# Preparing the second batch's rows in the last turn of the first, and the routed bias as a 65th row of the lora matrix

### What is the reference?

```python
x = x + _L0_attn_ref(_layernorm(x), ...)      # causal attention with rotary embedding
x = x + _L0_ffn_ref(_layernorm(x), ...)       # x @ kernel + bias
x = x + _L1_attn_ref(_layernorm(x), ...)      # decay attention, below
x = x + _L1_ffn_ref(_layernorm(x), ...)       # routed FFN, below

def _layernorm(x, axis=-1, eps=1e-05):
    m = jnp.mean(x, axis=axis, keepdims=True)
    v = jnp.var(x, axis=axis, keepdims=True)
    return (x - m) / jnp.sqrt(v + eps)

# decay attention: 32 heads of 128, blocks of 32 rows
qkv = jax.nn.silu(hidden_states @ qkv_w.T)
...
intra = jnp.einsum('bhnm,bhmd->bhnd', scores * diag_decay, cv)
inter = jnp.einsum('bhnd,bhde->bhne', cq * q_decay, kv)
kv_next = kv * block_decay + jnp.einsum('bhnd,bhne->bhde', ck * k_decay, cv)
...
xf = attn * rsqrt(mean(attn * attn) + EPS)
return sigmoid(hidden_states @ gate_w.T) * (norm_w * xf) @ out_w.T

# routed FFN: ranks 8, 16, 32, 64; the best one of four is taken
out = jnp.einsum('bsd,od->bso', hidden_states, W) + b
probs = softmax(x @ gate_w.T + gate_b)
routing_weights, selected = top_k(probs, 1)
routing_weights = routing_weights / sum(routing_weights)
lora_outputs = [x @ A[:r].T @ B[:, :r].T for r in RANKS]
return out + selected lora output * routing_weights
```

### What does the change do?

For batch 0, the loop on PE, ACT and DVE now runs 15 turns, and a second copy of the turn's code follows with `turn_rows` true; batch 1 keeps a loop of 16. SP and POOL keep 16 turns in both. In the copy DVE makes batch 1's row scales ahead of ("v", 0), and ACT takes their root at ("split", "o", 0). In place of ("split", "h0", 2) ACT normalises the eight row tiles of batch 1 (from the upper half of X into the lower half), copies the high parts, and does that split between the tiles 3 and 4. PE transposes a tile behind every ("project", t), into the ps_a banks, and DVE takes the low part behind every addition into acc. `normalize_transposed` is gone. The DMA of batch 1's rows waits for ("p", "h1", 5) instead of ("p", "h1", 3). In the routed FFN the bias is loaded into a 65th row of lb_T, POOL sets the 65th row of lora_T to one, and the lora product adds the bias; the 16 additions on POOL and the waits for them are gone.

```diff
-                    wait_product(sp, last, ("p", "h1", 3))
+                    wait_product(sp, last, ("p", "h1", 5))
...
-                if b:
-                    n_scalar(act)
-                with act.Fori(TURNS * b, TURNS * (b + 1)) as it:
+                def normalize_z(z):
+
+                    _, _, scaled, rstd, offset = next_rows
+                    act.wait_ge(scaled, 1)
+                    act.wait_ge(sems.x_back, 16)
+                    nc.scalar.activation(X[:, z, :], X[:, C + z, :], ACT.Identity, bias=offset[:, z:z + 1],
+                                         scale=rstd[:, z:z + 1]).then_inc(sems.z_normed, 1)
+
+                def high_z(z):
+                    act.wait_ge(sems.z_turned, z + 1)
+                    nc.scalar.copy(xT_hi[:, :, z * P:(z + 1) * P], z_banks[z]).then_inc(sems.z_hi, 1)
+
+                def turn(it, turn_rows):
                     for event in ORDER:
                         kind = event[0]
+                        if turn_rows and event == ("split", "o", 0):
+                            next_rows[1](act)
+                        if turn_rows and event == ("split", "h0", 2):
+                            for z in range(C + 3):
+                                if z == 4:
+                                    split_high(it, event)
+                                if z < C:
+                                    normalize_z(z)
+                                if z >= 3:
+                                    high_z(z - 3)
+                            continue
...
+                with act.Fori(TURNS * b, DONE - LAST) as it:
+                    turn(it, False)
+                if LAST:
+                    turn(DONE - 1, True)
...
+                def low_z(z):
+                    dve.wait_ge(sems.z_hi, z + 1)
+                    dve.tensor_tensor(xT_lo[:, :, z * P:(z + 1) * P], z_banks[z], xT_hi[:, :, z * P:(z + 1) * P],
+                                      ALU.subtract).then_inc(sems.z_lo, 1)
...
+                        if turn_rows and event == ("v", 0):
+                            next_rows[0](dve)
...
+                            if turn_rows:
+                                low_z(t)
...
+                def turn_z(z):
+                    pe.wait_ge(sems.z_normed, z + 1)
+                    if z >= NA:
+                        pe.wait_ge(sems.z_lo, z - NA + 1)
+                    else:
+                        pe.wait_ge(sems.a_read[z], a_reads(DONE - 1, LA - NA + z))
+                    for c in range(KC):
+                        mm = pe.transpose(ps_a[z % NA][:, chunk(c)], X[:, z, c * P:(c + 1) * P], ident_f[:, :])
+                    mm.then_inc(sems.z_turned, 1)
...
+                            if h and turn_rows:
+                                turn_z(t)
...
+                if b:
+                    pe.wait_ge(sems.z_lo, C)
...
-        lb_T = core.sb("ffn1_lb_T", [MAX_R, DIM])
-        bias = core.sb("ffn1_bias", [P, DIM])
+        lb_T = core.sb("ffn1_lb_T", [MAX_R + 1, DIM])
...
-                sp.dma_start(bias[:, :], b_dram.unsqueeze(0).broadcast_to([P, DIM])).then_inc(bias_in, 16)
+                sp.dma_start(lb_T[MAX_R:MAX_R + 1, :], b_dram.unsqueeze(0)).then_inc(bias_in, 16)
...
-                pool.wait_ge(bias_in, 32)
-                for t in range(TILES):
-
-                    pool.wait_ge(normed, t + 1)
-                    nc.gpsimd.tensor_tensor(X[:, t, :], X[:, t, :], bias[:, :], ALU.add).then_inc(biased, 1)
+                nc.gpsimd.memset(lora_T[MAX_R:MAX_R + 1, :, :], 1.0).then_inc(ones_set, 1)
...
-                    dve.wait_ge(biased, t + 1)
```

More of the change, by code:

```diff
@@ L1199, in _ @@
                         transpose_z(z)
[L1202 to L1245, removed]
 class DecayBuffers:
@@ L1269, in __init__ @@
         self.sq = core.sb("l1_sq", [P, 512])
-        self.spare_at = core.places["l1_sq"]
         self.sq_sum = core.sb("l1_sq_sum", [P, SEQ])
@@ L1321 @@
     whole: object
+    z_normed: object
+    z_turned: object
+    z_hi: object
+    z_lo: object
 def decay_semaphores(core):
@@ L1360, in linear_attend @@
         NP_, NA = L1_BANKS
+        LAST = 1 if b < BATCH - 1 else 0
         RMS_STEPS = 6
@@ L1400, in linear_attend @@
         acc, sq, sq_sum, rms = buf.acc, buf.sq, buf.sq_sum, buf.rms[b]
[L1402 to L1405, removed]
+        next_rows = row_scales(core, f"{tag}z", stats_in, slice(C, 2 * C)) if b < BATCH - 1 else None
+        z_banks = [ps_a[z % NA][:, :].rearrange("p (c n) -> p c n", n=P) for z in range(C)]
         def wait_product(eng, it, event):
@@ L1801, in _ @@
                                               ).then_inc(sems.p_read[t % NP_], 1)
+                            if turn_rows:
+                                low_z(t)
+                sums_of_rows()
+                with dve.Fori(TURNS * b, DONE - LAST) as it:
+                    turn(it, False)
+                if LAST:
+                    turn(DONE - 1, True)
                 for n in range(NP_):
@@ L1916, in _ @@
                         mm.then_inc(sems.a_ready, 1)
+                if b:
+                    pe.wait_ge(sems.z_lo, C)
+                with pe.Fori(TURNS * b, DONE - LAST) as it:
+                    turn(it, False)
+                if LAST:
+                    turn(DONE - 1, True)
                 pe.wait_ge(sems.cleared, 3 * b + 2)
@@ L1982, in routed_ffn @@
         added = core.sem("ffn1_added")
-        biased = core.sem("ffn1_biased")
+        ones_set = core.sem("ffn1_ones_set")
         finished = core.sem("ffn1_finished")
@@ L2025, in _ @@
                 act.wait_ge(turned, KC + 2)
-                nc.scalar.copy(lb_T[:, :], ps_lT[0:MAX_R, :]).then_inc(lb_done, 1)
+                nc.scalar.copy(lb_T[0:MAX_R, :], ps_lT[0:MAX_R, :]).then_inc(lb_done, 1)
                 for s in range(-1, TILES + 2):
@@ L2045, in _ @@
                             act.wait_ge(lora_done, t - 1)
-                        nc.scalar.copy(lora_T[:, i, :], ps_lT[0:MAX_R, 0:P]).then_inc(lora_kept, 1)
+                        nc.scalar.copy(lora_T[0:MAX_R, i, :], ps_lT[0:MAX_R, 0:P]).then_inc(lora_kept, 1)
             @block.vector
@@ L2175, in _ @@
                 pe.wait_ge(lb_done, 1)
+                pe.wait_ge(bias_in, 32)
+                pe.wait_ge(ones_set, 1)
                 def turn_lora(t):
```

10 lines of the change are left out of this document (5 added, 5 removed).

### Where does the old version spend its time?

How to read it: one execution, slowest core, us unless ns; L and a number is a source line. 1 busy time by engine, 2 the same in 40 slices (tenths; PEclk the granted TensorE clock), 3 DMA queues, 4 the chain that set the end, 5 groups by cost and what they waited for, 6 DMA issues and landing times. The chain is left out here.

```text
span 3090.1 us, 54423 instructions
## 1 busy us (share of the span) xinstructions
PE 2953.2 (96%) x18200; PEld 2350.5 (76%) x18200; DVE 1598.5 (52%) x2742; ACT 1440.7 (47%) x2510; POOL 1413.1 (46%) x1243
## 2 busy tenths in 40 slices
PE   7799999989999999999999989999999999999958
PEld 6444444358888888888888878888888888888846
DVE  6677777637444444334444446434444443444478
ACT  5266666644444444444444444444444444444421
POOL 5411111122555555555555554554555555455531
PEclk9799999999999999999999998999999999999979
DMA  4411212002111111111111120111111111111121
GB/s 142 120 27 28 40 27 40 15 32 72 45 37 44 44 37 44 48 44 37 44 44 37 44 95 28 46 53 38 39 49 37 37 48 51 37 42 47 52 87 55
DMA packets 102712, 149.58 MB, mean 48 GB/s; under 512 B 24228, under 2 KB 44452, under 8 KB 102376
## 3 DMA queue, kind: packets, MB, share of 16 engines
q1 hardware_dynamic: 102632, 148.52, 16.5%
HBM read 129.74 MB, written 18.35 MB: 48 GB/s over the span
## 5 line engine op out<-in xcount | busy, mean ns | idle before, releaser
L1860 PE MATMUL bank<-l_xC,l_w_T 128*128 128x512 f32 x2304 | 561.9, 393 | 0.0
L1860 PEld LDWEIGHTS bank<-l_xC,l_w_T 128*128 128x128 f32 x2304 | 428.1, 188 | 87.9
L1860 PE MATMUL bank<-l_xT,l_w_T 128*128 128x512 f32 x1728 | 453.2, 401 | 6.5 <-DVE l_gT L1753 6.5
L789 DVE TENSOR_REDUCE att_max<-bank 128x1 f32<-128x640 f32 (+6 forms) x352 | 354.7, 1027 | 107.0 <-PE bank L829 103.4
L752 ACT ACTIVATE att_exp<-bank 128x512 f32<-128x512 f32 x576 | 323.6, 596 | 148.8 <-PE bank L844 142.7
L1753 DVE TENSOR_TENSOR l_kT<-bank,l_qT 128x512 f32<-128x512 f32 x128 | 88.5, 692 | 577.8 <-PE bank L1860 577.8
L1829 PEld LDWEIGHTS bank<-l_v_T,l_xT 128*128 128x128 f32 x3072 | 376.5, 191 | 7.4 <-issue 5.0
L1829 PE MATMUL bank<-l_v_T,l_xT 128*128 128x256 f32 x3072 | 377.8, 285 | 4.4 <-PEq L1013 2.7
L1860 PEld LDWEIGHTS bank<-l_xT,l_w_T 128*128 128x128 f32 x1728 | 310.6, 188 | 69.6 <-DVE l_gT L1753 12.7
L1875 PE MATMUL bank<-l_o_T,l_y_hi 128*128 128x512 f32 x1024 | 324.1, 393 | 0.0
L1595 POOL TENSOR_TENSOR l_qd<-l_qT,l_q_decay 128x1024 f32<-128x1024 f32 x64 | 151.9, 2373 | 372.7 <-ACT l_qT L1658 372.7
(11 more groups left out here) (281 smaller groups left out, 5067.1 us busy)
## 6 DMA issues: line engine op xcount, KB each, us to landing
l_w_raw<-in_L_attn_qkv_w SPq DMA_DIRECT2D x196, 256.0 KB, 2.8
l_w_raw<-in_L_attn_gate_w SPq DMA_DIRECT2D x66, 256.0 KB, 2.7
l_o_raw<-in_L_attn_out_w SPq DMA_DIRECT2D x33, 512.0 KB, 3.5
query_parts<-att_exp SPq DMA_DIRECT2D x48, 128.0 KB
att_QT<-query_parts SPq DMA_DIRECT2D x16, 384.0 KB, 5.5
X<-x_rows SPq DMA_DIRECT2D x3, 2048.0 KB, 13.6
X<-in_L_attn_x SPq DMA_DIRECT2D x4, 1024.0 KB, 11.2
att_QT<-query_parts SPq DMA_DIRECT2D x16, 256.0 KB, 5.5
```

What stands on the lines that cost most here:

```text
L789: dve.tensor_reduce(mx[:, g % 2, heads[0]:heads[-1] + 1, q], columns(slot, q, len(heads), step), AX_X, ALU.max).then_inc(s_read, 1)
L1860: mm = pe.matmul(ps_p[p_bank(event)][:, :], w[:, SLOT[pair], LEFT[i], P * c:P * c + P], quarter(i, x, xc, c), start=(n == 0 and i in (1, 6 ...
```

### How fast was the old version?

| what | us |
|---|---|
| median of 3 runs | 3093.97 |
| smallest and largest | 3090.79, 3095.16 |
| the profiled execution, its own time | 3091.87 |
| its span | 3090.1 |

### What did the forecast say?

PE was taken to bound the decay stage, except at the nearly idle joint between batches, and DVE to pace the FFN; 8.1 + 0.9 + 10.1 = 19.1 us off 3091.87 gave 3072.8, with the median's 2.1 3075, range 3067 to 3086.

### Did it help?

The kernel now needs 0.64% less time.

The changed kernel takes 3073.19 us (median of four runs, 3070.73 to 3074.59) beside 3092.38 for the kernel before (four runs, 3090.43 to 3095.16): a ratio of 0.9936, 95% interval 0.9919 to 0.9954. The profiled execution took 3073.01 us, 18.86 less than the one before. The forecast was 3075, for the profiled execution 3072.8.

A forecast was written before the change was run, and what follows sets the result against it.

The forecast's parts named there:

- The longer last turn: Batch 0's end: 16.8 us of normalisation go, the last turn grows by 8.7, batch 1 starts at 1858.5; gain 8.1 us.
- The order of ACT as the reason: Last turn: the cast waiting for POOL delays tile 4 to 1843.6, so PE waits for additions until 1846.3 and 1847.6.
- The clock in the longer turn: Rival: the clock falls while PE waits in the last turn; joint gives only 1.7 us, total 3081; chance 0.13.
- The first v products: Batch 1's start: 13.28 us instead of 14.14, as at batch 0's start; gain 0.9, ends 0 and 2.5.
- The table loads: Last turn, ACT: two loads of 1.28 us for the root fit with slack 1.5 us; cost nothing.
- The row scales: Last turn's start: some eleven DVE operations of 0.2 us, hidden behind eight v products of 11.68 us.
- The copied code: Last turn's second copy on PE, ACT and DVE: by the skill's account of instruction fetch, no dearer than the loop.
- The slower rival: Last turn: the copied code's instructions come late, ten waits of 2.74 us lose 25.3 us; 3102, chance 0.03.
- The FFN: Routed FFN: without POOL's bias addition 13 row tiles save 0.78 us each; gain 10.1, ends 7.0 and 14.3.
- The price of PE's own row tile: Routed FFN: PE's own work per row tile takes some 5.1 to 5.3 us, just fitting the 5.08 left of 5.86.
- The sum: Whole kernel: 8.1 + 0.9 + 10.1 = 19.1 us gained; 3072.8 profiled, 3075 as median.

The follow-up runs named there:

- both edits: Changed kernel with the cast of h0's sums behind ACT's seventh normalisation and DVE's low parts one addition later: 3071.24 us, ratio 0.993.
- the move of the cast: Changed kernel with the cast of h0's sums behind ACT's seventh normalisation instead of the fourth: 3071.69 us, ratio 0.9932.
- the filled joint: Changed kernel with unused PE products, four ahead of batch 1's sums of squares and seven behind them: 3072.34 us, ratio 0.9934.
- the FFN half alone: Kernel before with only the changed kernel's routed FFN: 3083.84 us, ratio 0.9967.
- the changed kernel's second profile: Changed kernel without further edits, measured again beside the kernel with three moves: 3074.74 us, ratio 0.9943.

### Why was the prediction right?

- **The longer last turn: right, step by step.** Less the 0.43 us of shift, tile 4 is normalised at 1843.5 (forecast 1843.6), ("first", 6) starts at 1846.2 (1846.3), ("first", 7) at 1847.4 (1847.6), the last addition ends at 1853.8 (1854.1), the v product starts at 1858.5 (1858.5). The gain is 8.0, forecast 8.1. That it fits to 0.1 us is partly luck, as errors of 0.1 to 0.3 us cancel: the last addition came earlier, the rms chain took 3.85 instead of 3.72, and the end of the block cost 1858.97 - 1858.10 = 0.87 instead of 0.66. The transposes of a tile were priced too high: a project with them takes 1.13 us (from 1849.67 to 1850.80), without them 0.68, so they cost 0.45 and not 0.59. One wait was not foreseen: 1.43 us at the first transposes, for ACT's first normalisation. By the chain above it costs nothing here, as the later wait would only have been longer; with both edits it is the longest wait that PE still has in the turn, and no run takes it away.
- **The order of ACT as the reason: shown** by the move of the cast, 2.4 us.
- **The clock in the longer turn: the mechanism exists, its price was too high.** The prediction took 6.4 us more if all behind the wait ran at the lower level; in the two profiles of the unfilled joint where it happened ("project", 0) to the v product took 23.08 and 23.39 us, 0.9 to 1.6 more than the 21.84 to 22.18 of the others, since the clock was back after some 3.4 us.
- **The first v products: the number right, the gain not shown.** They take 13.37 us (forecast 13.28), and the run with the filled joint shows what makes them slow. But the 14.14 of the profile before is one draw: in the profile of the FFN half alone, whose joint is the old one, they take 13.04, and with the new joint, unfilled, 13.03 to 13.76. That the change itself gives the 0.8 us is not shown, and that this term came out is luck.

```profile
1867.26 13.04 PE L1829 MATMUL bank<-l_v_T,l_xT 128*128 128x256 f32 x96 [1.68 <-DVE l_xT L1231]
```

- **The table loads: right.** In the last turn ACT's rows are

```profile
1782.30 1.28 ACT L937 ACT_TABLE_LOAD   x1
1783.59 0.21 ACT L937 ACTIVATE rows_tmp_l1a0z<-rows_tmp_l1a0z 128x8 f32<-128x8 f32 x1
1783.71 0.60 ACT L1588 CAST l_o_T<-l_o_raw 128x512 fp32r<-128x512 f32 x1
1784.33 1.28 ACT L1619 ACT_TABLE_LOAD   x1
1785.62 0.98 ACT L1619 ACTIVATE l_v<-bank 128x256 f32<-128x256 f32 x3
```

The root starts 1.29 us after its load's start, the v read likewise, and PE's v products take 11.68 us without a wait. The drain that the Trainium skill adds ("ScalarE: Activation LUTs", section "What ACT_TABLE_LOAD costs", about 1.38 us) is not seen here; the measurement decides.
- **The row scales: hidden, but not of the price named.** The first of them met POOL's work on the weights and took 1.62 us instead of 0.2, a later one 1.23; both end when POOL's operation ends (1779.90 and 1779.86, 1785.70 and 1785.68). The cover of the v products was long enough.
- **The copied code: free.** From the last turn's first v product to its last head's output it is 53.11 us (1777.38 to 1830.49), in the loop before 53.17 (1776.87 to 1830.04). The slower rival is out.
- **The FFN: right in the tile, right in the sum by other parts.** The tile was forecast at 5.08 and is 5.07. The gain was put at 13 tiles of 0.78. In the row of lora products eleven tiles go from 5.86 to 5.07 and a twelfth from 5.19 to 4.19: 9.6; the thirteenth stands in the first tiles and gave 1.3, and the end after the last lora product takes 0.5 us more. 10.4 in all. The 1.3 depends on how the clock comes up at the start of the FFN (last section): from the sums of squares to the first lora product it is 53.8 us before, 52.5 after, and 55.0 in the changed kernel's second profile. The price of PE's own row tile, 5.1 to 5.3, was too high: without its wait it is 4.84.
- **The sum.** In the profiles 8.0 + 0.8 + 10.4, less the shift of 0.4, make 18.8 of the 18.86 us.

### What carries over to other kernels?

When work is moved into a stretch that is bound by one engine, write down the order of every helper engine there: of the 8.8 us that the moved work still cost here, about 3.6 are its transposes on the bound engine (eight times 0.45), and 3.64 went with the order of one cast on ACT and of DVE's low parts. A tiny operation can set the pace of a stage when another engine's instruction holds it up to its end: look at the longest beside the median of a line, and ask what runs at that moment. Where a gap on PE cannot be closed, products that nobody needs can hold the clock for the work behind it.

### What did the runs show of the hardware that was not expected?

A DVE operation on 128x1 elements with two SBUF inputs waits for the end of a POOL addition that began before it, 160 ns become 1260; begun 0.05 us ahead of POOL's, it goes through, and the next one waits.

The granted clock behind the same wait of PE, 2.2 us, stayed at 1.00 in six profiles and fell in three, to means of 0.64 to 0.67 over the 4.4 us directly behind it. The start of the FFN has the same uncertainty: from the sums of squares to the first lora product the changed kernel took 52.5 us in its first profile and 55.0 in its second, in which the clock came up later in the first products and fell once more in the third row tile. Of seven profiles with this same FFN, four took 52.5 to 52.7 us there and three 54.9 to 55.0. These 2.3 us are as large as what the single moves above gain; how much of the spread between runs comes from there the runs don't separate.
